# Pair loads for tiles 60 to 71 of a streamed adjacency product, with a raw-ring bound of 8 pieces at the end

**Profile.** The page is one execution under the profiler, slowest core; times in us unless marked ns, Lnnn a source line. Parts: engine busy times, 40 slices in busy tenths (PEclk is TensorE's granted clock), DMA queues, the critical chain, the costliest instruction groups (busy, mean ns, idle before and its releaser), DMA issues.

```text
span 180.6 us, 2421 instructions; the slowest of 8 cores (178.7 to 180.6 us)
## 1 busy us (share of the span) xinstructions
PE 167.7 (93%) x898; PEld 139.4 (77%) x898; DVE 144.1 (80%) x150; ACT 111.1 (62%) x105; POOL 0.7 (0%) x6
## 2 busy tenths in 40 slices
PE   6659889999899999999799999999999999999992
PEld 4447767798688888888677888888887788887881
DVE  4368897587999975987588966969978998977891
ACT  3161857758696655846557639368566885857750
POOL 1000000000000000000000000000000000000000
PEclk9987999999999999999999999999999999999999
DMA  6999999999999999999999999999999999999932
GB/s 183 238 309 314 338 360 319 332 334 345 336 327 346 328 365 328 344 316 338 341 345 334 347 331 316 343 352 342 345 329 337 315 312 299 339 331 325 286 114 86
DMA packets 10459, 56.74 MB, mean 314 GB/s; under 512 B 1184, under 2 KB 1728, under 8 KB 6992
## 3 DMA queue, kind: packets, MB, share of 16 engines
q1 hardware_dynamic: 10448, 56.59, 94.8%
HBM read 55.95 MB, written 0.64 MB: 313 GB/s over the span
## 4 chain that ended last, share of the span: by engine, by line
DMA 59%; PE 22%; DVE 8%; ACT 4%; issue 3%; SPq 2%; DVEq 0%
DMA a_ring<-adj_blocks 59%; PE sums L532 21%; DVE low_ring L437 5%; ACT high_ring L374 4%; DVE h_sum L422 2%; PE h_ps L525 1%; SPq L341 1%; SPq L347 0%; SPq L348 0%; SPq L333 0%; DVE h_low L429 0%; SPq L346 0%; DVE xo L446 0%; SPq L343 0%; DVEq L436 0%
## 5 line engine op out<-in xcount | busy, mean ns | idle before, releaser
L437 DVE TENSOR_TENSOR low_ring<-a_ring,high_ring 128x1250 fp32r<-128x1250 f32 (+3 forms) x81 | 111.6, 1410 | 25.6 <-ACT high_ring L374 25.2
L374 ACT ACTIVATE high_ring<-a_ring 128x1250 fp32r<-128x1250 f32 (+3 forms) x81 | 94.9, 1206 | 52.4 <-DMA a_ring<-adj_blocks 52.2
L532 PE MATMUL sums<-high_ring,h_high 128*128 128x512 f32 (+1 forms) x234 | 60.2, 363 | 5.9 <-ACT high_ring L374 5.9
L532 PE MATMUL sums<-low_ring,h_high 128*128 128x512 f32 (+1 forms) x234 | 59.6, 362 | 1.5 <-DVE low_ring L437 1.3
L532 PE MATMUL sums<-high_ring,h_low 128*128 128x512 f32 (+1 forms) x234 | 58.8, 358 | 0.5 <-DVE h_low L429 0.5
L532 PEld LDWEIGHTS sums<-high_ring,h_high 128*128 128x128 f32 x234 | 38.7, 191 | 13.3 <-issue 7.3
L532 PEld LDWEIGHTS sums<-low_ring,h_high 128*128 128x128 f32 x234 | 38.5, 191 | 11.6 <-DVE low_ring L437 5.0
L532 PEld LDWEIGHTS sums<-high_ring,h_low 128*128 128x128 f32 x234 | 38.7, 191 | 7.8 <-DVE h_low L429 0.8
L525 PE MATMUL h_ps<-first,item_ring 128*128 128x128 f32 x144 | 18.1, 275 | 0.0
L525 PEld LDWEIGHTS h_ps<-first,item_ring 128*128 128x128 f32 x144 | 17.0, 192 | 0.5
L367 ACT ACTIVATE h_high<-h_sum 128x768 fp32r<-128x768 f32 x13 | 10.8, 834 | 9.6 <-DVE h_sum L422 9.6
(11 more groups left out here) (36 smaller groups left out, 20.3 us busy)
## 6 DMA issues: line engine op xcount, KB each, us to landing
a_ring<-adj_blocks SPq DMA_DIRECT2D x17, 1280.0 KB, 18.8
a_ring<-adj_blocks SPq DMA_DIRECT2D x16, 640.0 KB, 9.9
a_ring<-adj_blocks SPq DMA_DIRECT2D x5, 1228.0 KB, 18.2
a_ring<-adj_blocks SPq DMA_DIRECT2D x5, 1152.0 KB, 17.3
item_ring<-item_groups SPq DMA_DIRECT2D x12, 384.0 KB, 17.7
a_ring<-adj_blocks SPq DMA_DIRECT2D x7, 512.0 KB, 8.1
xr<-x_rows SPq DMA_DIRECT2D x1, 640.0 KB, 11.6
a_ring<-adj_blocks SPq DMA_DIRECT2D x1, 588.0 KB, 9.1
```

The costliest lines, as they stand in the source:

```text
L374: nc.scalar.activation(ring(high_ring, HIGH_UNITS, i), raw(i), ACT.Copy).then_inc(high_done, 1)
L437: nc.vector.tensor_tensor(ring(low_ring, LOW_UNITS, i), raw(i), ring(high_ring, HIGH_UNITS, i).bitcast(F32), ALU.subtract).then_inc(low_do ...
L532: return nc.tensor.matmul(sums[b][:, 0:WIDTHS[b]], weights[:, at:at + HID], moving[:, lo:hi], start=start, stop=stop)
```

**Old kernel.**

| | us |
|---|---|
| time before, median of 2 runs | 181.78 (181.68 to 181.87) |
| time of the profiled execution | 182.37 |
| its span, slowest core | 180.6 |
| its spans, all cores | 178.7 to 180.6 |
| TensorE matmul busy | 167.7 (93%) |
| VectorE busy | 144.1 (80%) |
| ScalarE busy | 111.1 (62%) |
| moved by DMA | 56.74 MB, mean 314 GB/s |

**Task.**

```python
h = jnp.maximum(_layernorm(x, axis=-1), 0.0)
# _L0_gnn_ref(user_feat=h, item_feat, adj, ...)
h_items = item_feat @ W_item.T + b_item
b = user_feat @ W_user.T + b_user
out = x + jax.nn.relu(adj @ h_items + b)
```

**Patch.** Tiles 60 to 71 become six loads of two tiles each, as tiles 6 to 59 already were. A pair has one semaphore and one wait, so ScalarE can start on its first tile only when the whole pair has landed, and the pair is issued when its second tile's bound allows. The lowest bound of the raw ring becomes 8 pieces. It is reached at tile 62 and holds for all later pieces; above 8 the bound is as before. The rest of the diff writes the same nine end pieces in another form: tiles 72 to 77 and their cuts are unchanged.

```diff
-END_CUTS = ((2, 2, 2), (2, 2, 2), (3, 2, 1))
+BY_BANK = {72: ((2, 2, 2), (2, 2, 2), (3, 2, 1))}
+WHOLE_TILES = min(BY_BANK)
...
 SINGLES = 6
-PAIRS_END = TILES - 18
-LOADS = [(t,) for t in range(SINGLES)] + [(t, t + 1) for t in range(SINGLES, PAIRS_END, 2)]
-LOADS += [(t,) for t in range(PAIRS_END, TILES - END_TILES)]
-LOADS += [(i,) for i in range(END_PIECE, N_PIECES)]
+LOADS = [(t,) for t in range(SINGLES)] + [(t, t + 1) for t in range(SINGLES, WHOLE_TILES, 2)]
+LOADS += [(i,) for i in range(WHOLE_TILES, N_PIECES)]
...
-LAST_UNITS = 6
+LAST_UNITS = 8
+SHRINK_FROM = 54
...
 def raw_window(i):
 
-    return max(LAST_UNITS, min(A_UNITS, 2 * LAST_UNITS - (i - (TILES - 24)) // 2))
+    return max(LAST_UNITS, min(A_UNITS, A_UNITS - (i - SHRINK_FROM) // 2))
```

More of the change, by code:

```diff
@@ L30 @@
 BANK_AT = [sum(WIDTHS[:b]) for b in range(BANKS)]
-END_TILES = 6
 GROUP_TILES = 6
-END_CUTS = ((2, 2, 2), (2, 2, 2), (3, 2, 1))
+BY_BANK = {72: ((2, 2, 2), (2, 2, 2), (3, 2, 1))}
+WHOLE_TILES = min(BY_BANK)
 UNIT = -(-USERS // 16) * 16
@@ L38 @@
 PIECES = []
-for tile_ in range(TILES - END_TILES):
+for tile_ in range(WHOLE_TILES):
     PIECES.append(Piece((tile_,), tuple(range(BANKS))))
[L41 to L48, removed]
+LAST_PIECE = [0] * BANKS
+for start_, banks_ in BY_BANK.items():
+    for bank_, cuts_ in enumerate(banks_):
+        t_ = start_
+        for n_ in cuts_:
+            PIECES.append(Piece(tuple(range(t_, t_ + n_)), (bank_,)))
+            t_ += n_
+        LAST_PIECE[bank_] = len(PIECES) - 1
 N_PIECES = len(PIECES)
@@ L65 @@
 A_UNITS, HIGH_UNITS, LOW_UNITS = 12, 8, 6
-LAST_UNITS = 6
+LAST_UNITS = 8
+SHRINK_FROM = 54
 CUT = 256
-WHOLE_TILES = TILES - END_TILES
 GROUP_SIZES = (GROUP_TILES,) * (TILES // GROUP_TILES)
@@ L118 @@
 assert sum(GROUP_SIZES) == TILES
-assert all(piece_cols_ <= UNIT for piece_cols_ in (n * w for cuts, w in zip(END_CUTS, WIDTHS) for n in cuts))
-assert all(sum(cuts) == END_TILES for cuts in END_CUTS)
+assert all(sum(cuts) == end - start for start, end in zip(BY_BANK, [*list(BY_BANK)[1:], TILES]) for cuts in BY_BANK[start])
+assert all(n * w <= UNIT for banks in BY_BANK.values() for cuts, w in zip(banks, WIDTHS) for n in cuts)
 def piece_width(piece):
```

**Outcome.** About level: a run takes 0.49% more time than it did.

The changed kernel took 183.13 us (median of 30 runs, 182.59 to 184.6), the kernel before 182.26 us beside it (29 runs). The ratio is 1.0049, with a 95% interval of 1.0032 to 1.0065: slower by about 0.9 us, a small loss but clear of the noise. The kernel before was itself 0.5 us slower here than in the two runs that the prediction started from (182.26 against 181.78 us). The profiled execution took 182.83 us, with a span of 181.0 us on its slowest core and 179.8 to 181.0 us over all cores.

A forecast was written before the change was run, and what follows sets the result against it. The prediction took the kernel to be bound by TensorE and the DMA engines, almost level. From 181.78 us it added 0.8 for the held first tiles after absorbed idle time and subtracted 0.7 for faster transfers: 181.9 us, range 180.6 to 183.4.

The forecast's parts named there:

- TensorE and the transfers run level, little idle time to win: Stretches from 150 and 155 us: TensorE busy all 5.00 us, DMA 0.99 to 1.00; only 2.5 us of low-part waits from 110 us.
- The first tile of a pair waits for the second: Tiles 60 to 71: tile 66 starts at 156.6 us, 1.2 us late; tiles 68 to 71 may add 0.3 us.
- TensorE's waits ahead of the end take 0.7 of the 1.5 us: Ahead of the end: idle time absorbs perhaps 0.7 us of the delay, one wait of 0.52 us shown; about 0.8 us remains.
- The transfers get back the higher rate, and all 0.7 us of it comes off the arrivals: Ten us of single-tile transfers: pairs keep 336 GB/s in place of 307 and 317, so arrivals come 0.7 us earlier.
- The dip in rate: Other side: dip belongs to single loads and short bound; most of 2.5 us waits goes, ending near 180.5 us.
- The bound of 6 doesn't starve the transfers: Ring's lower bound: transfers show no gap, so raising it from 6 to 8 by itself should only lengthen the queue.

**Why the prediction was right in its range and too low in its sum.**

The main cause of the loss is that the first tile of a pair is held until the second has landed. With that hold alone put into the kernel before, its single loads and its bound of 6 untouched, the kernel took 183.28 us against 182.14, +1.1 us (ratio 1.0057, 1.0028 to 1.0086). The whole change measured +0.9 us (183.13 against 182.26, ratio 1.0049, 1.0032 to 1.0065) and on the chip of the hold +1.0 us (1.0041, 1.0015 to 1.0068). The forecast was 181.9 us from 181.78, +0.1 us, with a range of 180.6 to 183.4 that held the time.

The distance of the time from the forecast, 1.2 us, has two parts: 0.5 us is the starting point (181.78 us as the median of two runs, 182.26 us as that of 29), 0.8 us is the sum of the change, +0.1 us in place of +0.9.

- **TensorE and the transfers run level, little idle time to win: right.** On the slowest cores the DMA share was 0.99 to 1.01 and the granted clock 1.00 in the stretches from 150 to 160 us, before and after.
- **The first tile of a pair waits for the second: right. Its size, 1.2 us by tile 66 and 1.5 us in all: too high.** It was 1.10 us in all, and most of it came later. In the means of eight cores, in one profile of each kernel, TensorE was 0.41 us late at tile 66, 0.48 at tile 68, 0.99 at tile 70 and 1.10 at the first end piece. I had worked from one core, on which tile 67 landed at 155.3 us; the mean was 154.16. That tile 66 started at 156.68 us on the slowest core, where I had expected 156.6, is luck: TensorE had stopped at tile 64, for 0.49 us of idle matmul and then 0.33 us for the low part, and tile 66 itself waited for nothing; the two profiles also have different slowest cores. The Trainium skill says in "DMA: Bandwidth & Descriptors", section "Why a DMA increments its semaphore by 16 and not by 1", that only the full count tells that all the data have landed; a lower value doesn't tell which bytes have. The trace agrees: ScalarE was idle for 2.40 us, then made the two copies of the pair in a row.
- **TensorE's waits ahead of the end take 0.7 of the 1.5 us: wrong.** TensorE began the first end piece 1.10 us later and VectorE the last finish 1.07 us later, so 0.03 us was taken up. The wait of 0.52 us on which I had built this stood on the slowest core; two others had one of 0.20 and 0.26 us, five had none: from the first end piece to the last finish that core took 11.00 us in the kernel before, the other seven 10.65 to 10.76. After the change seven cores took 10.64 to 10.65 and the slowest one 10.92, with a wait of 0.44 us. Where there was more idle time in the end, a late TensorE did use it: with single loads and a bound of 8 the end took 10.72 to 11.51 us, and with the copy held as in a pair 10.64 to 10.65. What makes the wait on the slowest core stays open. VectorE finishes bank 0 just ahead of the late low part, at 171.12 us before and 172.22 after, and that finish waits for TensorE; but with bank 0 finished one piece later the kernel took 185.96 us against 185.15 (1.0042, 1.0019 to 1.0065), which can't be told from the change as it is.
- **The transfers get back the higher rate, and all 0.7 us of it comes off the arrivals: wrong.** The rate did rise, from 311 to 338 GB/s between 145 and 150 us and from 314 to 333 between 150 and 155 (means of eight cores). But the loads that were waited for landed no earlier: the pair of tiles 66 and 67 at 154.20 us, where tile 67 had landed at 154.16, that of tiles 70 and 71 at 161.89 against 161.81, and the last piece at 172.61 against 172.63. So the extra bytes belonged to later loads. The step that failed is that a rate was turned into an arrival. Arrivals did still count: on four of the eight cores the last transfer in the chain of waits was the pair of tiles 70 and 71, on the slowest core that of tiles 64 and 65. Whether the pairs would have landed later still at the old rate, no run shows.

  The dip in rate was also not one of single loads as such: the core that moved 307 and 317 GB/s from 150 to 160 us had moved 344 from 145 to 150 us, with single tiles landing too. Nor do the runs tie the gain to pairs: single loads with the bound of 8, on another chip, moved 312 and 331 GB/s in the two stretches from 145 to 155 us, the pairs with bank 0 finished later, on that same chip, 317 and 320, and the whole change, run again, 335 and 326. The Trainium skill recommends, in "DMA: Bandwidth & Descriptors", section "Rules for kernel authors", at least 1 MiB in a transfer for the highest bandwidth. The trace went that way (pairs of up to 1280 KB at 338 and 333 GB/s, single loads of up to 640 KB at 311 and 314), but no run here separates the size from the bound.
- **The bound of 6 doesn't starve the transfers: right for single loads, not for pairs.** With pairs and the bound left at 6 the kernel took 187.69 us against 185.15 (1.0134, 1.0090 to 1.0179), and the DMA share from 145 to 150 us fell to 0.84 as the mean of the cores. The raised bound with single loads measured 1.0027 (1.0006 to 1.0048), a loss at the edge of what can be measured, whose cause stays open.

The two terms that failed were both credits, 0.7 us each: the one for idle time found only 0.03 us to use, the one for the rate moved no landing. Without them and with the delay at its measured 1.1 us in place of 1.5, the sum is 181.78 + 1.1 = 182.9 us, or +1.1 us against the measured +0.9.

The chain of waits of the changed kernel on its slowest core shows who held the end (start, us, what):

```profile
141.24 10.32 DMA a_ring<-adj_blocks
...
151.59 1.26 ACT high_ring L372
...
152.98 1.38 PE sums L530 x6
...
154.38 19.69 PE sums L530 x94
...
174.09 4.14 PE sums L530 x26
```

From 141.2 to 151.6 us the chain is the transfer of the pair of tiles 64 and 65; behind it come one copy and then TensorE to the end. On four other cores, one with a span only 0.3 us shorter, the landing of tiles 70 and 71 stands in that place.

**What to carry to other kernels.**

Where the consumer has little backlog, a transfer merged from two holds its first half back until the second has landed, even if it moves the bytes faster. It costs most where the reserve is thinnest: holding six copies back cost 1.1 us here, about half of it in the last two pairs. So small loads belong where the stream's reserve has run out. When a higher rate is booked as a gain, follow the landing of the load that is waited for, as the extra bytes may belong to later ones. When idle time is booked as slack, look at all cores: here nearly all of it stood on one of eight. And a ring's bound in tiles is another bound in transfers: six places hold six single loads but only three pairs.

**What the runs showed of the hardware.**

The ring's bound weighed very differently by the size of a load: with six places, single loads kept the DMA engines at a share of 0.97 to 1.02 in every stretch from 140 to 170 us on the slowest core, pairs let one core's fall to 0.70 and its rate to 233 GB/s. The rate of the stream also changed while the share stayed at about 1: in the means of eight cores, between 145 and 155 us, 311 to 314 GB/s with single loads and the bound of 6, 333 to 338 with pairs and the bound of 8 (which of the two counts was not separated, and in two other profiles of pairs with that bound, one with a bank finished later, it was 317 to 335). The DMA share didn't tell the rate here.
